# Spreading the keys of an attention block by DMA instead of by repeated ScalarE evacuations

### What does this kernel compute?

```python
h = jnp.take(W, x, axis=1) moved to the last axis + b             # 16 x 256 x 256
def attn(query):                                                  # S=16, B=256, H=16, hd=16
    lin = jnp.einsum('sbe,fe->sbf', query, in_proj_weight) + in_proj_bias
    lin = lin.reshape(S, B * H, 3, hd)
    q, k, v = lin[:, :, 0, :], lin[:, :, 1, :], lin[:, :, 2, :]
    scores = jnp.einsum('sbd,tbd->bst', q, k) * hd ** -0.5
    ctx = jnp.einsum('bst,tbd->sbd', softmax(scores), v).reshape(S, B, E)
    return jnp.einsum('sbe,fe->sbf', ctx, out_proj_weight) + out_proj_bias
def ffn(x):                                                       # 256 -> 1024 -> 256
    h = gelu(jnp.einsum('bsd,fd->bsf', x, ternary(W1)) + b1)
    return jnp.einsum('bsf,df->bsd', h, ternary(W2)) + b2
h = h + attn(layernorm(h))
h = h + ffn(layernorm(h))
```

### What was edited?

From chunk 2 on, ACT evacuates each half of the keys once, into a new tile `k_own`, with the bias of all heads (a new pair of columns) and the scale `w_down`. Eight DMAs per chunk, issued by SP, then copy 16 rows each (both halves, 32 KB) into the quarter of `k_x` that belongs to the head. Zeros in the other rows are left there by chunks 0 and 1, which still go the old way and fill both buffers. The transfers stand in the SP queue behind the store of the values and the prefill, and ahead of the transposes of the second layernorm and of the value loads. The scores wait for the landings. On ACT, both key pieces now stand right behind the values, ahead of `high_part2` and the gelus; before, they stood between the gelus.

```diff
+COL_KEY = COL_HEAD + HQ
+N_COLS = COL_KEY + KT
...
+        k_own = sb("k_own", [P, 2, KT, CT])
...
+            def keys_placed(c):
+
+                sp.wait_ge(own_ready, c - 1)
+                sp.wait_ge(scores_done, c - 1)
+                for r in range(HALVES):
+                    for h in range(HQ):
+                        rows16 = slice(64 * r + 16 * h, 64 * r + 16 * h + 16)
+                        sp.dma_start(k_x[rows16, c % 2, :, h, :], k_own[rows16, c % 2]).then_inc(kx_landed[c % 2], 16)
...
                 if live(s + 7):
                     prefill(s + 7)
+                if 2 <= s + 1 < NC:
+                    keys_placed(s + 1)
                 if live(s - 1):
                     n2_turned(s - 1)
...
-                    if c >= 2:
-                        act_e.wait_ge(scores_done, c - 1)
-                for h in range(HQ):
-                    col = COL_BK + g * HQ + h
-                    last = nc.scalar.activation(k_x[:, c % 2, g, h, :], ps[:, BANK_K, g * CT:(g + 1) * CT],
-                                                ACT.Identity, bias=cols_sb[:, col:col + 1], scale=k_down[:, h:h + 1])
-                if g == KT - 1:
-                    last.then_inc(kx_ready, 1)
+                    if c >= 4:
+                        act_e.wait_ge(kx_landed[c % 2], 16 * NH // 2 * (c // 2 - 1))
+                if c < 2:
+                    for h in range(HQ):
+                        col = COL_BK + g * HQ + h
+                        last = nc.scalar.activation(k_x[:, c, g, h, :], ps[:, BANK_K, g * CT:(g + 1) * CT],
+                                                    ACT.Identity, bias=cols_sb[:, col:col + 1], scale=k_down[:, h:h + 1])
+                    if g == KT - 1:
+                        last.then_inc(kx_ready, 1)
+                else:
+                    last = nc.scalar.activation(k_own[:, c % 2, g, :], ps[:, BANK_K, g * CT:(g + 1) * CT], ACT.Identity,
+                                                bias=cols_sb[:, COL_KEY + g:COL_KEY + g + 1], scale=w_down[:])
+                    if g == KT - 1:
+                        last.then_inc(own_ready, 1)
...
                     values(s + 1)
+                if live(s + 1):
+                    keys(s + 1, 0)
+                    keys(s + 1, 1)
                 if live(s - 1):
                     high_part2(s - 1)
                 if m is None:
-                    if live(s + 1):
-                        keys(s + 1, 0)
                     high_context(s)
-                    if live(s + 1):
-                        keys(s + 1, 1)
                 else:
                     gelu(m, 0)
                     gelu(m, 1)
                     high_context(s)
-                    gelu(m, 2)
-                    if live(s + 1):
-                        keys(s + 1, 0)
-                    gelu(m, 3)
-                    gelu(m, 4)
-                    if live(s + 1):
-                        keys(s + 1, 1)
-                    for f in range(5, FB):
+                    for f in range(2, FB):
                         gelu(m, f)
...
-                pe.wait_ge(kx_ready, c + 1)
+                if c < 2:
+                    pe.wait_ge(kx_ready, c + 1)
+                else:
+                    pe.wait_ge(kx_landed[c % 2], 16 * NH // 2 * (c // 2))
...
+                elif c <= 2:
+                    pe.wait_ge(kx_ready, c)
                 else:
-                    pe.wait_ge(kx_ready, c)
+                    pe.wait_ge(own_ready, c - 2)
```

More of the change, by code:

```diff
@@ L44 @@
 COL_BQ, COL_BK, COL_BV, COL_B1, COL_HEAD = 0, 2, 10, 12, 20
-N_COLS = COL_HEAD + HQ
+COL_KEY = COL_HEAD + HQ
+N_COLS = COL_KEY + KT
 ROW_TOK, ROW_BO, ROW_B2 = 0, 1, 2
@@ L139, in build @@
         n2_landed, vw_landed = sem("n2_landed"), sem("vw_landed")
+        kx_landed = [sem(f"kx_landed{i}") for i in range(2)]
         (ones_ready, v_cleared, v_ones_ready, expo_ready, masks_ready) = (
@@ L155, in build @@
         (n1t_done, n1t_hi, n1t_lo) = (sem(n) for n in ("n1t_done", "n1t_hi", "n1t_lo"))
-        (k_done, q_done, v_done, kx_ready, qs_ready, vs_ready) = (
-            sem(n) for n in ("k_done", "q_done", "v_done", "kx_ready", "qs_ready", "vs_ready"))
+        (k_done, q_done, v_done, kx_ready, own_ready, qs_ready, vs_ready) = (
+            sem(n) for n in ("k_done", "q_done", "v_done", "kx_ready", "own_ready", "qs_ready", "vs_ready"))
         (scores_done, max_done, shift_done, exp_done, pt_done, pts_ready, ctx_done, inv_done, ctxn_ready, ct_done,
@@ L1049 @@
     b_k = np.where(head[:, None, :] > 0, by_partition(b_in[:, 1])[:, :, None], 0.0).reshape(P, KT * HQ)
-    cols = cont(np.concatenate([by_partition(b_in[:, 0]), b_k, by_partition(b_in[:, 2]), by_partition(L0_ffn_b1), head],
+    cols = cont(np.concatenate([by_partition(b_in[:, 0]), b_k, by_partition(b_in[:, 2]), by_partition(L0_ffn_b1), head, by_partition(b_in[:, 1])],
                                axis=1).astype(np.float32))
```

### What does the profiler show before the change?

How to read it: one execution, slowest core, us unless ns; L and a number is a source line. 1 busy time by engine, 2 the same in 40 slices (tenths; PEclk the granted TensorE clock), 3 DMA queues, 4 the chain that set the end, 5 groups by cost and what they waited for, 6 DMA issues and landing times.

```text
span 356.3 us, 9773 instructions
## 1 busy us (share of the span) xinstructions
PE 298.0 (84%) x4000; PEld 222.5 (62%) x4000; DVE 255.5 (72%) x532; ACT 204.9 (57%) x345; POOL 123.1 (35%) x133
## 2 busy tenths in 40 slices
PE   8634739595989999889988998899889989598996
PEld 8523638474747774778567856785578558464645
DVE  7645545888889588867887688768776776639382
ACT  1117532745597549763986398548864886354060
POOL 3536740726352626171707180614040302021100
PEclk9958857878999999999999999999999999969899
DMA  7843990849392949295938886668257573521401
GB/s 264 222 161 59 198 158 2 149 91 195 62 196 35 180 120 192 37 175 125 178 62 160 138 140 71 121 149 131 49 109 130 101 80 63 118 31 29 90 29 60
DMA packets 72076, 41.51 MB, mean 117 GB/s; under 512 B 52448, under 2 KB 64992, under 8 KB 71776
## 3 DMA queue, kind: packets, MB, share of 16 engines
q1 hardware_dynamic: 61952, 27.43, 35.1%
q0 software_dynamic: 9216, 12.59, 25.7%
q10 hardware_dynamic: 864, 0.88, 0.7%
HBM read 20.43 MB, written 8.39 MB: 81 GB/s over the span
## 4 chain that ended last, share of the span: by engine, by line
PE 48%; DVE 18%; ACT 16%; issue 10%; DMA 6%; POOL 1%; SPq 1%; ACTq 0%; DVEq 0%; POOLq 0%
PE ps L789 43%; ACT k_x L695 7%; ACT act L726 3%; DVE w L529 3%; DMA hid<-in_table,idx_sb 3%; DVE shifted L420 2%; DVE row_max L416 2%; PE ps L863 2%; PE ps L888 2%; DVE w L531 2%; DVE stats L349 2%; ACT prob_t L711 1%; POOL hid L284 1%; DMA v_x<-v_dram 1%; ACT n_parts L662 1%
## 5 line engine op out<-in xcount | busy, mean ns | idle before, releaser
L789 PE MATMUL ps<-t,w 128*128 128x256 bf16 x512 | 63.5, 278 | 9.5 <-DVE w L531 9.3
L789 PE MATMUL ps<-n_t,t 128*128 128x512 f16 x256 | 62.8, 385 | 6.8 <-ACT act L726 6.4
L300 POOL TENSOR_SCALAR var<-mom 128x2 f32<-128x2 f32 x16 | 8.8, 551 | 163.4 <-DVE mom L396 163.4
L789 PEld LDWEIGHTS ps<-t,w 128*128 128x128 f16 x512 | 49.0, 99 | 21.0 <-DVE w L531 13.7
L695 ACT ACTIVATE k_x<-ps,cols_sb,k_down 128x256 f32<-128x256 f32 x128 | 61.7, 578 | 0.0
L284 POOL DMA_INDIRECT hid<-in_table,idx_sb x32 | 54.3, 1697 | 12.8 <-issue 7.6
L726 ACT ACTIVATE act<-ps,cols_sb 128x512 f32<-128x512 f32 x64 | 42.5, 703 | 16.0 <-PE ps L789 15.5
L531 DVE TENSOR_TENSOR w<-act,w 128x512 f16<-128x512 f32 x64 | 44.3, 692 | 2.2
L789 PE MATMUL ps<-n_t,w_hi 128*128 128x256 f16 x256 | 40.4, 283 | 6.3 <-DVE n_t L372 6.3
L789 PEld LDWEIGHTS ps<-n_t,t 128*128 128x128 bf16 x256 | 22.6, 98 | 36.8 <-ACT act L726 14.7
L681 ACT ACTIVATE q_t<-ps,cols_sb,w_down 128x256 f32<-128x256 f32 x32 | 16.3, 560 | 34.1 <-PE ps L789 34.1
(11 more groups left out here) (88 smaller groups left out, 504.4 us busy)
## 6 DMA issues: line engine op xcount, KB each, us to landing
hid<-in_rows SPq DMA_DIRECT2D x16, 256.0 KB, 5.2
hid<-bo_all POOLq DMA_DIRECT2D x16, 256.0 KB, 4.1
v_dram<-v_sb SPq DMA_DIRECT2D x16, 256.0 KB, 4.3
v_x<-v_dram SPq DMA_DIRECT2D x64, 64.0 KB, 3.3
hid<-in_rows POOLq DMA_DIRECT2D x16, 256.0 KB, 5.4
out<-y SPq DMA_DIRECT2D x14, 256.0 KB, 3.2
w<-in_w SPq DMA_DIRECT2D x2, 1024.0 KB, 7.9
n_t<-n_parts SPq DMA_TRANSPOSE x60, 4.5
```

The source lines that it names most:

```text
L789: return nc.tensor.matmul(o, l, r, start=start, stop=stop)
```

### How fast was the old version?

| what | value |
|---|---|
| median of 3 runs | 360.23 us (358.88 to 360.61) |
| profiled execution, its own time | 358.08 us |
| its span in the profile | 356.3 us |
| busy PE / DVE / ACT / POOL | 84% / 72% / 57% / 35% |
| chain that ended last: PE, DVE, ACT, issue, DMA | 48%, 18%, 16%, 10%, 6% |
| of it ACT, `k_x` at L695 | 7% |
| L695: 128 activations, 128x256 | 61.7 us busy, 578 ns mean |
| `v_x<-v_dram`, 64 transfers of 64 KB | 3.3 us from issue to landing (median) |

### What happened to the run time?

Run time went up by 2.1%.

The changed kernel takes 366.52 us (median of 4, 366.23 to 370.5) against 360.18 us for the kernel before, measured beside it; ratio 1.0212, interval [1.0148, 1.0275]. Its profiled execution took 370.5 us with a span of 368.6 us, and that of before 358.08 us, so the two traces lie 12 us apart and not 6. About 2 us of that are there at step 1, ahead of the first copy; in what follows a step is therefore judged by how much the lag grows in it.

What follows compares the result with a forecast made beforehand. Keys bound the two steps before the feed-forward, ACT barely the up steps; late copies outweigh ACT's saving: +5.5 + 2.5 + 0.5 - 1.5 = +7, discounted to +5, giving 365.2 us, range 359.5 to 370.

Steps and rivals of the forecast that it cites:

- The first early step: Step with scores at 69.72, before the feed-forward: copies issued after the prefill land at 75.2, so scores start 5.5 us late.
- The 2.5 us: Estimated time for the last of eight key copies to land after the issues, below the value loads' 3.3 us median.
- 68.6 forecast: Time SP starts issuing key copies in the step with scores at 69.72, after the prefill ends at 68.54.
- The second early step: Next step before the feed-forward: the same sum makes scores about 2.5 us too late for row_max, which began at 89.87.
- 5.5 + 2.5: Losses forecast for the two steps before the feed-forward: scores 5.5 us late, then about 2.5 us too late for row_max.
- first term: Loss of 5.5 us from late scores in the step where they started at 69.72.
- second term: Loss of 2.5 us in the following step, scores coming too late for row_max, which began at 89.87.
- 4.1 + 2.5 us: Copy time on SP: eight issues of 0.5 us take 4.1 us, the last copy lands 2.5 us later.
- The discount of 2 us: Summed loss of +7 us lowered to +5 because DVE work in the early steps hides part.
- Down steps: Feed-forward down steps: keys should land just as scores start (198.74); 0.5 us of loss allowed in all.
- Up steps: Seven feed-forward up steps: block 2 slips 0.9 us, the 1.07 us wait before block 7 goes; about 1.5 us gained.

### Why was the prediction right in the sum, and where its terms were off?

**The main cause.** The change is 2.1% slower (366.5 against 360.2 us, ratio 1.0212 [1.0148, 1.0275]) because, in the two steps before the feed-forward starts, PE's scores wait for eight key copies that SP issues one after another, and PE has nothing else to do ahead of them: it stood idle 8.2 and 7.3 us there, where it had waited 2.6 us each time for ACT's keys. With chunks 2 and 3 put back to ACT's eight evacuations (and the keys of chunk 1 to their old place on ACT), and all from chunk 4 on kept, the ratio to the kernel before was 0.9992 [0.9962, 1.0022]: the whole loss hangs on these two steps. With all copies made, but into a spare tile that no one waits for (scores then read old keys), it was 0.9907 [0.9871, 0.9944]: it is the wait, not the traffic. With sixteen copies of half the size for these two chunks it was 1.0547 [1.0497, 1.0598]: it is the number of issues, not the bytes. The prediction gave 365.2 us, range 359.5 to 370, by this mechanism.

**The first early step, forecast to start its scores 5.5 us late: right, by two errors that cancel.** The scores came 5.7 us later, counted from the step before (77.46 - 56.06 after, 69.72 - 54.06 before). The prediction took 0.5 us per issue from the value loads and let the last copy land 2.5 us after the issues; the trace shows 0.65 us (5.22 us for eight) and 1.4 us, so one term was 1.1 us too small and the other 1.1 us too large. The 2.5 us were set against a median of 3.3 us that runs from the start of an issue; counted so, the last copy took 2.0 us. The start was right: keys were ready at 67.28, and SP reached them, behind the transfers ahead in its queue, at 70.80, which is 68.8 without the lag of 2.0 us from the step before, against 68.6 forecast. The Trainium skill, "DMA: Bandwidth & Descriptors", section "Rules for kernel authors", advises to join many small transfers into one, since under 64 KB they are mostly overhead; these were 32 KB, and the trace agrees: halving them made an issue no shorter (0.63 us).

**The second early step, forecast to make row_max 2.5 us late: low.** The lag of row_max (its start in a step, against the same step of the kernel before) grew by 3.7 us there and by 4.4 us in the step ahead of it, 8.1 us in sum, where the forecast had 5.5 + 2.5. That the sums agree is luck, as the forecast counted its first term at the scores and its second at row_max. In each of the two steps DVE's ternary work, behind which row_max ran in the kernel before, hid 1.3 us of the late scores: they came 5.7 us late and row_max 4.4, then (counted from row_max of the step before) 5.0 and 3.7. The trace of the kernel before gives 3.4 us for the second term and not 2.5: the prefill's issue ended at 84.21, the forecast 4.1 + 2.5 us put the scores at 90.8, row_max follows the start of the scores by 2.5 us, and it had begun at 89.87.

**The discount of 2 us because DVE work hides part: right in kind, too large.** DVE hid 1.3 us of the first term; the second was counted at row_max, where nothing more was left to hide. The 8 us that row_max lost stayed lost: putting the two chunks back was worth 2.2% (1.0212 to 0.9992), 7.9 us of 360.2.

**Down steps, forecast at 0.5 us in all: wrong by a factor of nine.** The prediction put the landing at the very start of the scores and took that as almost free. With issues of 0.65 us, and single ones up to 2.2 us, the copies came 0.8 to 1.75 us late in four of them, 4.5 us in sum (0.89, 0.80, 1.75, 1.06). Nothing stands against that: with no copies at all the lag of row_max stayed the same over a down step (0.79 us ahead of one and behind it), so ACT's saving is worth nothing there. Leaving out the copies of odd chunks as well as of chunks 2 and 3 (odd chunks are those whose keys are made in down steps) took the ratio from 0.9992 to 0.9913.

**Up steps, forecast at a gain of 0.2 us each, 1.5 in all: low.** The four later ones that the trace shows gained 0.7 us each; in the first the lag rose by 0.3 us and in the second it fell by 0.4, with PE waiting 0.41 and 0.20 us for copies. The prediction had the right two waits, the one that goes (1.07 us before the last up block) and the one that comes (block 2 waits for a gelu that starts later), but put the second at 0.9 us, the whole time of the two key pieces on ACT; these pushed the first gelu back by only 0.7 us and block 2 waited 0.60 us, and a second gap of about 0.2 us before block 5, which the prediction did not count, went as well. Without any copies (scores then read old keys), ACT's saving made the kernel 1.2% faster (0.9882 [0.9825, 0.9939]), about 4.2 us.

So the losses of the down steps and the gains of the up steps, both mis-sized by several us, cancel, and the early waits remain; that these two cancel is luck, and the forecast time owes its closeness in part to it. A kernel that made the eight evacuations of chunks 2 and 3 ahead of `ctx_hi` (1.0086 [1.0045, 1.0126]) lost 0.9% by that order against the same kernel with the early keys in their old places (0.9992). What stays open is why the profiled execution of the changed kernel took 370.5 us, 4 us over the median (no single step explains it), and why some issues took up to 2.2 us.

### What carries over to other kernels?

Before an engine's work is handed to transfers, count the issues and find the step where the consumer has nothing else to do: eight issues cost 5.2 us there, plus 1.4 us until the last had landed and 3.5 us of queue ahead of them, against 3.7 us of ACT work, of which 1.0 us stayed. In the later steps some 9 us of other matmuls stood between the ready keys and the scores. That was barely enough: PE waited at most 0.41 us in up steps, where ACT's saving counts, and up to 1.75 us in down steps, where it does not. So apply such a change by step, not everywhere: copied only for chunks made in up steps, the kernel became 0.9% faster than before. When a trace says that data lands just as it is wanted, price that as a loss, as every delay in the queue then shows. And count every such delay at the same place, at the engine that has other work to hide part of it.

### What did the runs show of the hardware?

SP is held by an issue about as long for 16 KB as for 32 KB (0.63 and 0.65 us, gaps included), and single issues took up to 2.2 us. In the changed kernel without its copies (keys early on ACT, scores not held up) the granted clock of TensorE in the first early step was 1.00 (2.4 GHz throughout), where the kernel before had 0.80, a mix of its levels (columns: window; length; busy us and instructions of PE, PEld, DVE, ACT, POOL; granted clock; DMA share; GB/s). First the kernel without copies, then the kernel before:

```profile
69.00:85.00 16.00, 10.26 (x198) 8.28 (x199) 14.49 (x31) 6.02 (x10) 8.26 (x9) 1.00 0.90 131
```

```profile
69.00:86.00 17.00, 12.05 (x196) 9.44 (x196) 14.62 (x31) 9.41 (x18) 8.05 (x9) 0.80 0.72 147
```

PE had idled 2.58 us ahead of its scores in the kernel before, and not in the other, whose scores began right behind the turned contexts; the same stretch of matmuls took 1.8 us less of PE. In the changed kernel PE idled 8.2 us there and the scores ran at a granted clock of 0.50, 1.2 GHz, as they did before: their 64 key matmuls took 1.94 us, and 1.93 before, against 1.20 us in the kernel without copies.
